# Keys times random projection as 64-row products, two heads on the two halves of the array's rows

### Which function is being tuned?

```python
xn = layernorm(x)                                     # x: 8192 x 512
# graph part: 131072 edges, sorted by dst
h = xn @ Wg.T;  gnn = segment_sum(vals[:, None] * h[col], row, 8192)
# mixer: 8 heads of 64, 256 random features
q, k, v = split(layernorm(xn) @ Wqkv + bqkv)
feat = lambda t: exp(t @ Pmat - max(t @ Pmat)) / sqrt(256)   # Pmat: 64 x 256, the same for every head
kv = einsum('bhnf,bhne->bhfe', feat(k), v);  k_sum = sum_n feat(k) + 1e-6
attn = (feat(q) @ kv) / (feat(q) @ k_sum)
y = xn + attn @ Wproj + bproj;  mix = y + gelu(layernorm(y) @ W1 + b1) @ W2 + b2
x = x + gnn + mix
# triangular feed-forward
out = x + tril(F2) @ gelu(tril(F1) @ layernorm(x) + fb1) + fb2
```

### What was edited?

The keys' projection is no longer one product of 128 rows with the block-diagonal matrix, four tiles one after the other, but for two tiles at a time a product of 64 rows for each head, head 0 on rows 0 to 63 of the array and head 1 on rows 64 to 127. A bank then holds one head and two tiles, where it held one tile and two heads. `kv_product` reads the features from their new places. ScalarE's and VectorE's instructions are the same. The queries' projection in the second stage is left as it was.

```diff
+            def features(banks, lhs):
+
+                for tt in range(2):
+                    for c, (p, q) in enumerate(PARTS):
+                        for e in range(2):
+                            rows = slice(e * DH, (e + 1) * DH)
+                            ins = mm(banks[e][:, tt * NF:(tt + 1) * NF], lhs(tt, rows, p),
+                                     pbd[rows, q, e * NF:(e + 1) * NF], start=c == 0, stop=c == len(PARTS) - 1)
+                            if tt and c == len(PARTS) - 1:
+                                ins.then_inc(mm_full, 1)
...
                 for r in range(4):
-                    e = r // 2
+                    e, at = r // 2, r % 2 * P
                     ins = mm3(ps[:, KV_BANK, r * VW:(r + 1) * VW],
-                              [([kp[:, h % 2, p, t, r * P:(r + 1) * P] for p in range(2)],
+                              [([kp[:, h % 2, p, t // 2 * 2 + e, t % 2 * NF + at:t % 2 * NF + at + P] for p in range(2)],
                                 [v[:, p, t, 2 * h + e, :] for p in range(2)]) for t in range(NT)])
...
                 for h in range(PAIRS):
-                    for t in range(NT):
-                        bank = a_bank(("e", NT * h + t), i, last)
-                        mm3(bank, [(both(kT, h, slice(t * P, (t + 1) * P)), both(pbd, al))]).then_inc(mm_full, 1)
+                    for t in range(0, NT, 2):
+                        banks = [a_bank(("e", NT * h + t + e), i, last) for e in range(2)]
+                        features(banks, lambda tt, rows, p: kT[rows, p, h, (t + tt) * P:(t + tt + 1) * P])
```

### What did one profiled run look like?

The page is one execution under the profiler, slowest core; times in us unless marked ns, Lnnn a source line. Parts: engine busy times, 40 slices in busy tenths (PEclk is TensorE's granted clock), DMA queues, the critical chain, the costliest instruction groups (busy, mean ns, idle before and its releaser), DMA issues.

```text
span 4406.7 us, 85125 instructions
## 1 busy us (share of the span) xinstructions
PE 3696.8 (84%) x21038; PEld 1945.0 (44%) x21038; DVE 3119.6 (71%) x6661; ACT 1566.2 (36%) x2858; POOL 2420.0 (55%) x2300
## 2 busy tenths in 40 slices
PE   3688888888888867999999998999999999996666
PEld 1243444344434444455445544544554554543334
DVE  6777777777777645677677667767766776677998
ACT  2455555555445431232232222223222322332222
POOL 3067777777776775555555555555555555432332
PEclk8799999999999988999999999999999999998788
DMA  3111111111111105555556555555555555533443
GB/s 122 60 50 59 49 40 50 59 49 40 50 59 40 50 21 178 162 176 166 165 158 184 154 164 166 167 169 161 182 151 168 169 175 164 132 115 148 158 162 116
DMA packets 225110, 529.37 MB, mean 120 GB/s; under 512 B 58994, under 2 KB 59122, under 8 KB 220276
## 3 DMA queue, kind: packets, MB, share of 16 engines
q0 software_dynamic: 124928, 303.70, 24.4%
q1 hardware_dynamic: 99828, 221.55, 13.7%
HBM read 420.83 MB, written 104.27 MB: 119 GB/s over the span
## 4 chain that ended last, share of the span: by engine, by line
PE 31%; POOL 23%; issue 20%; DVE 17%; DVEq 3%; DMA 2%; ACT 2%; SPq 1%; POOLq 0%; ACTq 0%
PE ps L1491 26%; POOL slots_d L664 23%; DVE arena L1225 4%; PE ps L1737 2%; DVE arena L1415 2%; PE ps L1528 1%; DVEq L1225 1%; DVE arena L1236 1%; DVE stats L1043 1%; DMA slots_d<-stage_rec,stage_addr 1%; DVEq L333 1%; DVE arena L1053 1%; DVE half_vy L1035 1%; DVE arena L1343 1%; DVE vpe L1268 1%
## 5 line engine op out<-in xcount | busy, mean ns | idle before, releaser
L679 POOL DMA_INDIRECT arena<-h_d,stage_dst x1152 | 1186.4, 1030 | 996.1 <-PE ps L1491 724.9
L1491 PE MATMUL ps<-arena 128*128 128x512 f16 (+1 forms) x8832 | 1510.0, 324 | 67.1 <-DMA arena<-h_d,stage_dst 37.5
L664 POOL DMA_INDIRECT slots_d<-stage_rec,stage_addr x1024 | 1028.6, 1004 | 352.0 <-issue 339.0
L1491 PEld LDWEIGHTS ps<-arena 128*128 128x128 f16 x8832 | 673.4, 102 | 767.0 <-issue 122.0
L1236 DVE SCALAR_TENSOR_TENSOR arena<-arena,keep,ps 128x512 f32<-128x512 f32 x576 | 427.9, 743 | 270.9 <-PE ps L1491 173.9
L851 ACT ACTIVATE arena<-ps,nmax 128x256 f32<-128x256 f32 x512 | 214.5, 470 | 883.3 <-DVE nmax L1327 883.3
L1225 DVE SCALAR_TENSOR_TENSOR arena<-lane_ids,slots 128x256 f16<-128x256 f32 x1156 | 507.1, 480 | 0.2 <-DVE slots L1392 0.2
L1491 PE MATMUL ps<-pbd,arena 128*128 128x512 f16 x1536 | 406.0, 390 | 48.2 <-DVE arena L1165 38.7
L1528 PE MATMUL ps<-ident,arena 128*128 128x128 f32 x1024 | 185.3, 333 | 297.7 <-DVE arena L1053 155.4
L1491 PE MATMUL ps<-arena,w_s 128*128 128x512 f16 x1536 | 344.6, 382 | 21.6 <-DVE arena L1382 21.6
L1491 PE MATMUL ps<-w_s,arena 128*128 128x512 f16 x1536 | 341.5, 379 | 2.2 <-DVE arena L1382 2.2
(11 more groups left out here) (192 smaller groups left out, 4655.3 us busy)
## 6 DMA issues: line engine op xcount, KB each, us to landing
arena<-in_x SPq DMA_DIRECT2D x32, 1024.0 KB, 5.3
arena<-h_d,stage_dst POOLq DMA_INDIRECT x1152
arena<-qT_d SPq DMA_DIRECT2D x17, 1024.0 KB
arena<-xn_d SPq DMA_DIRECT2D x17, 1024.0 KB, 7.0
xn_d<-arena SPq DMA_DIRECT2D x16, 1024.0 KB, 4.3
qT_d<-arena SPq DMA_DIRECT2D x16, 1024.0 KB, 3.9
h_d<-arena SPq DMA_DIRECT2D x16, 1024.0 KB, 4.3
slots_d<-stage_rec,stage_addr POOLq DMA_INDIRECT x1024
```

The source lines that it names most:

```text
L664: pool.indirect_dma_start(out=slots_d, out_offset=bass.IndirectOffsetOnAxis(ap=stage_addr[:, c:c + 1], axis=0), in_=stage_rec[:, c, :], in ...
L679: pool.indirect_dma_start(out=ring[:, gr % GS, t, :], out_offset=None, in_=h_d, in_offset=bass.IndirectOffsetOnAxis(ap=stage_dst[:, c:c + ...
L1491: ins = mm(bank, lhs[p], rhs[q], start=start and c == 0, stop=c == n - 1)
```

### How fast was the old version?

| | |
|---|---|
| median of 3 runs | 4401.64 us (4393.9 to 4412.21) |
| profiled execution, span | 4406.7 us |
| TensorE matmul busy | 3696.8 us, 84% |
| TensorE weight load busy | 1945.0 us, 44% |
| VectorE busy | 3119.6 us, 71% |
| ScalarE busy | 1566.2 us, 36% |
| GpSimd busy | 2420.0 us, 55% |
| matmuls of `pbd` (line 1491, 128x512) | 1536, 406.0 us, 390 ns each |
| chain that ended last | PE 31%, POOL 23% (line 664: 23%), issue 20%, DVE 17% |

### Faster or slower?

Slower: a run takes 0.87% more time than it did.

The changed kernel takes 4447.34 us, the median of four runs (4429.65 to 4450.1), beside 4402.56 us before: ratio 1.0087, 95% interval 1.0057 to 1.0117. The forecast was 4400. The run that was profiled is the fastest of the four, 4429.65 us with a span of 4427.9; before, the profiled span was 4406.7, so its trace has to explain 21.2 us of span (4427.9 less 4406.7).

The account below looks back on a forecast made before the run. The prediction took GpSimd's back-to-back indirect writes to bound the first stage. Only chunk 0's sooner addresses reach the end: 4401.6 minus 0 to 3, about 4400 us, 8 in 10 between 4385 and 4414.

Parts of the forecast that it names:

- less work on TensorE, off the path: First stage: chunks shorten by 0 to 3 us; only chunk 0 moves the end, the other 15 lengthen compute's lead.
- GpSimd set the first stage: End of the first stage: GpSimd, not TensorE, ends it, with 1,024 indirect writes issued back to back.
- The forecast's own rate: GpSimd's indirect writes in the first stage: one every 1.26 us (0.96 busy, 0.30 issue), 64 writes in 81 us.
- about 40 us at the last chunk: Lead of compute over GpSimd at the first stage's last chunk, which GpSimd was said to take up near 1575.
- VectorE and ScalarE, in which TensorE's waits end, do the same work: Features part of a chunk: TensorE's waits end in these engines, work unchanged, so a chunk shortens by only 0 to 3 us.
- TensorE's features take 5 us a chunk less: Keys' matmuls, 48 a chunk: products on different rows run together, saving TensorE 5 us a chunk, some 80 us busy time.
- The way to the other side: Keys' products: halves do not overlap, new weight loads cost 5 us a chunk, addresses 35 us late, 4437 us; slower by over 0.5%: 0.07.

### Why was the prediction wrong?

The forecast was 4400 us, no change; the measured time is 4447.34 against 4402.56 us.

**The main cause is TensorE's granted clock.** The prediction's sum had no term for it. In the part of a chunk where the features are made it was 1.00 before and is 0.82 in a long chunk after, a mean of the two levels 2.4 and 1.2 GHz. Ahead of a fall in the last three quarters TensorE had run twelve 64-row products in 0.83 us and then stood for 2.09 us (0.80 before); ahead of the one in the first quarter, twenty-four in 1.48 us and then 3.00 us (1.83 before). The graph product beside them, twelve 128x512 matmuls that the change does not touch, takes 3.9 to 4.3 us in place of 2.75 where the clock has fallen, up to four times a chunk. Middle chunks went from a mean of 87.7 us to 90.9, those with four long products to 92.1. The proof is a run that only gave TensorE more to do: with six more 128-row products in each of the three waits, otherwise the changed kernel, those three graph products are back at 2.76 us and the time is 4413.77 us beside 4406.88, ratio 1.0011 (1.0000 to 1.0022). The Trainium skill, in "TensorE: Matmul & The Clock Gate", section "What's actually happening", has TensorE's clock gated by how busy the array has been recently, with the lower rate as the default. The trace agrees with the first part: the granted clock of the features part went down to 0.82 where shorter bursts stood between longer pauses, and up to 0.95 with three of the pauses filled. No run here shows the default.

**The step that failed: less work on TensorE, off the path, makes a chunk's compute 0 to 3 us shorter and only lengthens its lead over GpSimd.** A middle chunk got 3.2 us longer. It was right that GpSimd set the first stage: 1,024 writes, 89.2 us a chunk, against 87.7 us of compute. (The forecast's own rate, one write every 1.26 us, makes 81 us a chunk, which would be less than compute's 87.7 and would leave no lead at all; writes and gaps that are longer on the mean, 1.00 and 0.34 us, and the waits between chunks make the rest. By 81 us GpSimd would also have taken up the last chunk at 1581, not near 1575 as the forecast has it; it did so at 1575.4.) But that is a lead of 1.5 us a chunk. The forecast spoke of about 40 us at the last chunk, and it was 44.6; at the fifteenth chunk it was only 23.9 us (its addresses at 1460.7, GpSimd's start on it at 1484.6), and the rest comes from the last chunk being short (70.0 us). With compute at 90.9 us a chunk the lead is gone until that short last chunk: GpSimd waits for addresses 12 times, not once, and its last write is issued 23.7 us later, 3.7 of them because the first chunk's addresses come later. The chain of waits shows the turn: 23% on GpSimd's writes before, 4% after. The lead should have been read as a rate, chunk against chunk, before anything was called off the path.

**Why a chunk was to shorten: VectorE and ScalarE, in which TensorE's waits end, do the same work.** The work is the same and its timing is not. A pair of tiles now needs two banks of PSUM at once, and the second one comes free only after VectorE's subtraction for the graph product; before, three of the four tiles were made ahead of that. That wait by itself, put into the kernel before with its full products, makes a middle chunk 88.7 us and the kernel 4412.07 us beside 4406.88, ratio 1.0004 (0.9988 to 1.0020): real, and hidden behind GpSimd. And with the joint wait taken out of the last three quarters while the 64-row form stayed, the time was still 4440.61 us. So it is not the main cause. It is a part of the pause behind which the clock is found low; the other part is that the products ahead of it are through sooner.

**TensorE's features take 5 us a chunk less.** Right for these products: twelve 64-row products take 0.83 us, six of 128 rows 1.47, eight times a chunk. The Trainium skill says the same in "TensorE: Matmul & The Clock Gate", section "Why this matters for your kernels": products on distinct row groups run concurrently; the 0.83 us agree. But what the products gave back, the clock took from others, and TensorE's busy time over the run is 3698.5 us, 3696.8 before.

**The way to the other side** was named as halves that do not overlap and open weight loads, 4437 us. The size was near, and so was the path by which it would reach the end (compute eats GpSimd's lead); the mechanism was wrong: the halves overlap. That its number came near is luck.

**The spread.** The profiled run, 4429.65 us, has eight of 13 middle chunks at 92.1 us and five near 88.8. Five times 3.3 us more would be 4446 us, where the other three runs lie (4446.11 to 4450.1). That they had four long products in every middle chunk is an inference; they have no trace here. A variant with one head's six products ahead of the other's had that in all 13 of them in its profiled run, 4466.6 us, the slowest of its four (median 4455.91).

**What stays open** is what exactly lowers the clock. With the joint wait and full 128-row products no graph product of the first stage was long. With the same wait and half of the 128-row products the clock fell in the first two quarters of most chunks and never in the last two. With 64-row products it fell in the last quarters too, even where TensorE had more product time and a shorter wait than in that run. So less work with longer pauses can lower it, and the 64-row form may weigh beside that; the runs point to it and do not show it. For the same products and the same pause go both ways: in the changed kernel's second quarter, behind 0.83 us of products and 2.09 us of waiting, the graph product was long in eight of 13 middle chunks and 2.76 us in the other five. With VectorE's subtraction for the graph product moved one place ahead (4418.99 us beside 4406.88), it was short in the third quarter in 11 of 13, behind that same pause, and long in the fourth in eleven, behind 1.84 us. A run with equal time in both forms was tried and did not give equal time, because TensorE overlaps the two heads whatever their order.

### What carries over to other kernels?

- Time saved on TensorE is not free when it is not the bottleneck: if a stretch becomes thin enough for the granted clock to fall, the untouched products around it slow down (here 4.1 us in place of 2.75). Look at the granted clock of that very stretch and at the time of a product that the change does not touch.
- Before calling an engine off the path, compare rates: here 87.7 against 89.2 us a chunk, 1.5 us of room. A lead at the end of a stage can come from a short last chunk.
- Products that fill a pair of banks at once wait for the later of the two. Look at what frees each bank, and in what order, before joining them.

### What did the runs show of the hardware that was not expected?

- A chunk settled in one of two lengths: 88.8 us with two long graph products and 92.1 with four, nothing between, in one execution of one kernel (the first of the 13 took 89.2).
- Six more 128x512 products in each of three waits of 2.09 us brought the median from 4447.34 us down to 4413.77: work that nobody reads paid for itself through the clock (0.95 in the features part in place of 0.82).
- Of 64-row products issued as six for one half of the rows and then six for the other, the second six begin 0.24 us after the first begin, not when the first are through (0.65 us later): twelve take 1.06 us, 0.83 when the halves alternate.
